# Second feed-forward product with tokens on partitions, and the first normalisation's scale and shift kept as rows

**Profiler page.** How to read it: one execution, slowest core, us unless ns; L and a number is a source line. 1 busy time by engine, 2 the same in 40 slices (tenths; PEclk the granted TensorE clock), 3 DMA queues, 4 the chain that set the end, 5 groups by cost and what they waited for, 6 DMA issues and landing times. The chain is left out here.

```text
span 1221.1 us, 19627 instructions
## 1 busy us (share of the span) xinstructions
PE 1145.4 (94%) x5353; PEld 718.5 (59%) x5353; DVE 963.8 (79%) x3409; ACT 817.2 (67%) x1346; POOL 829.5 (68%) x960
## 2 busy tenths in 40 slices
PE   6999989999999999999999999999999997679977
PEld 5888873444555555555555555555555554548966
DVE  6999974787888888888888888888888888856446
ACT  2444432566888888888888888888888875535335
POOL 4777761144677777777777777777777777657774
PEclk9999998999999999999999999999999999679679
DMA  2000005000000200200200200200110020336463
GB/s 97 2 1 2 1 1 203 1 1 0 1 1 1 102 1 1 102 1 1 102 1 1 94 9 1 78 25 1 54 55 1 1 87 1 76 88 209 153 194 88
DMA packets 43037, 56.12 MB, mean 46 GB/s; under 512 B 13702, under 2 KB 32616, under 8 KB 42929
## 3 DMA queue, kind: packets, MB, share of 16 engines
q1 hardware_dynamic: 35760, 43.05, 10.9%
q0 software_dynamic: 7168, 11.81, 3.2%
HBM read 40.94 MB, written 24.66 MB: 54 GB/s over the span
## 5 line engine op out<-in xcount | busy, mean ns | idle before, releaser
L698 PE MATMUL bank<-xt,wf 128*128 128x512 f32 x512 | 251.8, 594 | 2.4 <-DVE c_fourth L1135 1.2
L819 PE MATMUL bank<-c_second,wf 128*128 128x512 f32 x512 | 230.3, 592 | 1.4 <-DVE c_fifth L1215 1.4
L939 ACT ACTIVATE c_second<-bank,wf 128x512 f32<-128x512 f32 x256 | 168.0, 681 | 63.2 <-PE bank L698 62.8
L819 PEld LDWEIGHTS bank<-c_second,wf 128*128 128x128 f32 x512 | 96.8, 190 | 121.2 <-issue 121.2
L1441 POOL TENSOR_TENSOR c_first<-c_first 128x512 f32<-128x512 f32 x64 | 81.4, 1272 | 112.4 <-ACT c_first L988 112.4
L462 POOL TENSOR_TENSOR c_ln_rstd<-c_ln_var,mhalf 128x4 f32<-128x4 f32 x128 | 130.8, 1022 | 10.0
L1455 POOL TENSOR_TENSOR c_third<-c_third,xt 128x512 f32<-128x512 f32 x64 | 81.4, 1272 | 47.8 <-ACT c_third L1025 47.8
L698 PEld LDWEIGHTS bank<-xt,wf 128*128 128x128 f32 x512 | 82.6, 191 | 37.3 <-issue 32.4
L1479 POOL TENSOR_TENSOR c_third<-c_third,base 128x512 f32<-128x512 f32 x64 | 81.3, 1270 | 24.9 <-ACT c_third L950 18.2
L469 DVE TENSOR_SCALAR base<-bank,c_ln_mv,c_ln_rstd 128x128 f32<-128x128 f32 x256 | 87.0, 402 | 4.1 <-POOL c_ln_rstd L462 4.1
L1142 DVE TENSOR_TENSOR c_third<-bank,c_third 128x512 f32<-128x512 f32 x64 | 44.2, 691 | 56.2 <-PE bank L709 56.1
(11 more groups left out here) (231 smaller groups left out, 2777.5 us busy)
## 6 DMA issues: line engine op xcount, KB each, us to landing
contrib<-zeros SPq DMA_DIRECT2D x32, 512.0 KB, 5.3
c_first<-in_wgu SPq DMA_DIRECT2D x32, 192.0 KB
c_first<-in_wd SPq DMA_DIRECT2D x32, 96.0 KB
wf<-in_w SPq DMA_DIRECT2D x8, 258.0 KB, 2.9
wf<-in_w SPq DMA_DIRECT2D x8, 256.5 KB, 2.9
xt<-in_xt SPq DMA_DIRECT2D x8, 256.0 KB, 5.6
rows<-base SPq DMA_DIRECT2D x8, 256.0 KB, 4.0
out<-c_third SPq DMA_DIRECT2D x32, 64.0 KB
```

The lines of the kernel that those rows point to most:

```text
L698: pe.matmul(b_h[j % 2][:], k.wf1[:, g % 2, j * P:(j + 1) * P], k.xt[:, at(c)], start=True, stop=True).then_inc(hp_done, 1)
L819: mm = pe.matmul(b_g[:], k.wf2[:, g % 2, j * D:(j + 1) * D], h[:, c % 2, j, :], start=j == 0, stop=j == NF - 1)
L939: act.activation(h[:, c % 2, j, :], b_h[j % 2][:], ACT.Gelu_apprx_tanh, bias=k.wf1[:, g % 2, FF + j:FF + j + 1]).then_inc(hg_done, 1)
```

**Timings so far.**

| what | value |
| --- | --- |
| median of 3 runs (lowest to highest) | 1223.24 us (1222.23 to 1225.17) |
| profiled execution: own time, span | 1222.84 us, 1221.1 us |
| TensorE matmul busy | 1145.4 us (94%) |
| VectorE busy | 963.8 us (79%) |
| ScalarE busy | 817.2 us (67%) |
| GpSimd busy | 829.5 us (68%) |
| mean granted TensorE clock | 0.963 |
| add of a bias row to a PSUM bank by VectorE (L1142), 128x512, x64 | 691 ns each |
| gelu by ScalarE from SBUF (L950), 128x512, x64 | 630 ns each |
| shift, scale and eviction by ScalarE (L979), 128x512 | 777 ns each |
| the same by VectorE (L1271), 128x512 | 810 ns each |

**Computes.**

```python
for i in range(8):                                   # NUM_BLOCKS
    residual = x
    Q = fmap(x @ Wq[i] + bq[i]); K = fmap(x @ Wk[i] + bk[i]); value = x @ Wv[i] + bv[i]
    KV = einsum('nsh,nsh->nh', K, value); Ksum = sum(K, axis=1)
    V = Q * KV[:, None, :] / (Q * Ksum[:, None, :] + 1e-6)
    x = _ln(gelu(V @ Wo[i] + bo[i]) + residual, ln1_s[i], ln1_b[i])
    residual = x
    h = gelu(x @ W1[i] + b1[i])                      # 128 -> 512
    ff_out = gelu(h @ W2[i] + b2[i])                 # 512 -> 128
    x = _ln(ff_out + residual, ln2_s[i], ln2_b[i])
```

**Modification.** The second product now takes the hidden activations as the stationary operand, so that its result has tokens on partitions. The forward transposes of `L2` fall away. The bias of that product is a row now and is added by VectorE from PSUM; ScalarE applies gelu in place in SBUF, later in its step than before. The residual is the first normalisation's result with tokens on partitions: VectorE multiplies it by the scale row (`gain_done`), GpSimd adds the shift row (`r1_done`). ScalarE evicts the transposed copy with scale and shift. The ring of `L1` grows from two to three items.

```diff
@@ TensorE
-                    for j in range(NF):
-                        pe.wait_ge(hg_done, n * NF + j + 1)
-                        mm = pe.matmul(b_g[:], k.wf2[:, g % 2, j * D:(j + 1) * D], h[:, c % 2, j, :], start=j == 0, stop=j == NF - 1)
+                    pe.wait_ge(hg_done, n * NF + NF)
+                    for q in range(TPC):
+                        for j in range(NF):
+                            mm = pe.matmul(b_g[:, q * D:(q + 1) * D], h[:, c % 2, j, q * P:(q + 1) * P], k.wf2[:, g % 2, j * D:(j + 1) * D],
+                                           start=j == 0, stop=j == NF - 1)
                     mm.then_inc(w2_done, 1)
-                if i := item(s, A_N2):
-                    n, g, c = i
...
-                    norm_fwd(pe, k, L2, n, c)
@@ ScalarE
-                if i := item(s, A_W2):
-                    n, g, c = i
-                    act.wait_ge(w2_done, n + 1)
-                    done(act, L2.y_ready, s, A_W2 + 1)
-                    act.activation(g2[:], b_g[:], ACT.Gelu_apprx_tanh, bias=k.wf2[:, g % 2, NF * D:NF * D + 1]).then_inc(g2_done, 1)
...
                 gelu_half(s, 0)
+                if i := item(s, A_W2):
+                    n, g, c = i
+                    act.wait_ge(zb2_done, n + 1)
+                    act.activation(g2[:], g2[:], ACT.Gelu_apprx_tanh).then_inc(g2_done, 1)
+                if i := item(s, A_N1):
...
+                    act.wait_ge(L1.back_done, n + 1)
...
+                    act.activation(k.xt[:, at(c)], b_back[:], ACT.Identity, bias=k.ln1[:, g % 2, 1:2],
+                                   scale=k.ln1[:, g % 2, 0:1]).then_inc(x1_done, 1)
                 if chunk(s, 0) is None:
                     out_gelu(s)
                 gelu_half(s, 2)
@@ VectorE (after qf and kf of the same step)
+                if i := item(s, A_W2):
+                    n, g, c = i
+                    dve.wait_ge(w2_done, n + 1)
+                    done(dve, L2.y_ready, s, A_W2 + 1)
+                    dve.tensor_tensor(chunks(g2), chunks(b_g[:]), column(g, 3), ALU.add).then_inc(zb2_done, 1)
                 if i := item(s, A_N2):
                     n, g, c = i
                     norm_stats(dve, k, L2, n, c)
@@
                     dve.wait_ge(L1.back_done, n + 1)
-                    if n < NC:
-                        dve.wait_ge(copied, n + 1)
-                    dve.tensor_scalar(k.xt[:, at(c)], b_back[:], k.ln1[:, g % 2, 0:1], k.ln1[:, g % 2, 1:2],
-                                      ALU.mult, ALU.add).then_inc(x1_done, 1)
+                    dve.tensor_tensor(x1_rows(n), x1_rows(n), column(g, 4), ALU.mult).then_inc(gain_done, 1)
@@ GpSimd (ahead of qz)
+                if i := item(s, A_W1):
+                    n, g, c = i
+                    if c == 0:
+                        weights(pool, g)
+                    pool.wait_ge(gain_done, n + 1)
+                    pool.tensor_tensor(x1_rows(n), x1_rows(n), column(g, 5), ALU.add).then_inc(r1_done, 1)
@@
                     pool.wait_ge(g2_done, n + 1)
-                    done(pool, L2.fwd_done, s, A_W2 + 2)
-                    pool.tensor_tensor(L2.y[:, c % 2, :], g2[:], k.xt[:, at(c)], ALU.add).then_inc(L2.y_ready, 1)
+                    pool.wait_ge(r1_done, n + 1)
+                    done(pool, L2.xn_done, s, A_W2 + 2)
+                    pool.tensor_tensor(chunks(L2.y[:, c % 2, :]), chunks(g2), x1_rows(n), ALU.add).then_inc(L2.y_ready, 1)
                 if i := item(s, A_N2):
                     n, g, c = i
                     norm_rstd(pool, k, L2, n, c)
```

**Outcome.** The changed kernel takes 1565.85 us (median of 4 runs, 1564.61 to 1567.13) against 1223.9 us before (4 runs too): the ratio is 1.28, with a 95% interval of 1.2779 to 1.2821. It is 342 us slower. The prediction was 1234 us, in a range of 1217 to 1249 us.

What follows compares the result with a forecast made beforehand. A ring of waits through VectorE, ScalarE and GpSimd was to bound the step: 6.3 + 4.11 + 0.69 + 0.63 + some 0.1 = 11.83 us, taken as 11.85 us; over some 58 steps +11 us, so 1234 us, range 1217 to 1249 us.

Steps and rivals of the forecast that it cites:

- A step takes 11.66 us and TensorE sets the pace: In the blocks before the change, between two GpSimd residual adds: 11.66 us, TensorE running through without a gap.
- TensorE saves some 0.35 us a step: Second product about 3.5 us instead of 3.43 us plus 0.44 us of transposes, leaving TensorE about 11.3 us.
- Another ring of waits takes over: Gelu waits for VectorE's bias add, GpSimd's residual add for gelu, next rstd behind it; one turn per step, 11.83 us.
- the ring: Cycle of waits through VectorE, ScalarE and GpSimd, summed to 11.83 us, 0.17 us above the step before.
- From residual add to the next rstd: GpSimd's part of the cycle: 6.62 us, less 0.23 us of waiting and about 0.1 us more, 6.3 us.
- From rstd to the end of kf: From the start of rstd through the first normalisation, qf and kf on VectorE: 4.11 us, read before the change.
- Bias add, gelu and hand-over: VectorE's bias add 0.69 us, ScalarE's gelu from SBUF 0.63 us, handing over some 0.1 us.
- a wait of 0.23 us: Waiting shown in GpSimd's 6.62 us from residual add to next rstd, subtracted to reach 6.3 us.
- the sum: Total of the predicted cycle of waits: 11.83 us a step, raised a little to 11.85 us.
- VectorE (about 0.3 us more): VectorE's added work per step, bringing it close to a full step, as with ScalarE at about 0.7 us more.
- The forecast of a slower kernel: Whole kernel: 1234 us predicted, +11 us over some 58 undisturbed steps; chance of slower 0.73.

**Why the prediction was wrong.**

**The main cause of the measured outcome.** VectorE's operations that work from SBUF alone (`tensor_scalar` from SBUF to SBUF, `tensor_tensor` with both inputs in SBUF) stood still while GpSimd worked on its SBUF tiles, and the change made them meet. It moved the input of the second normalisation ("second norm") from PSUM to SBUF, under three GpSimd operations in a row, and put GpSimd's new add of the shift row into the gap in which the first norm had run alone. Of the step's growth from 11.66 to 17.06 us, the second norm is 3.99 us instead of 1.36 us, the first norm 3.03 us instead of 1.11 us; these two excesses are 2.63 + 1.92 = 4.55 us. The multiply with the scale row takes 1.62 us where its shortest is 0.66 us, but only a part of that 0.96 us reached the step: VectorE waited 0.59 us for rstd (the reciprocal standard deviation) behind it, and freeing the multiply as well took 24.4 us of the whole time, about 0.4 us a step.

The proof: with both norms rewritten to read rstd from PSUM, the same arithmetic in another VectorE instruction, both norms took 1.12 us and the kernel fell from 1565.85 to 1391.72 us. That it is the place of the operand and not the instruction is shown twice. The multiply, the same instruction, fell from 1.38 to 0.65 us with the scale row in PSUM. And in the kernel before, the same `tensor_scalar` with its input in SBUF instead of PSUM made the kernel 137 us slower (1360.09 us). With rstd, the scale row and the constants of three short operations all from PSUM the changed kernel came to 1319.09 us, so that 246.8 of the 342 us (72%) were gone with the computation unchanged.

The Trainium skill, page "SBUF — State Buffer", section "Who interferes with whom", says that VectorE's second pair of SBUF ports is GpSimd's pair, that the operation which comes second blocks fully, that `tensor_scalar` can take both pairs when its operands meet certain conditions, and that a VectorE operation with two SBUF inputs contends with a GpSimd operation that reads SBUF. The trace agrees: 1292 ns in the median for one `tensor_scalar` of the second norm, beside GpSimd operations of 1.26 us, and 342 ns for the same arithmetic with one tile from SBUF and rstd from PSUM.

**Step by step.**

- "A step takes 11.66 us and TensorE sets the pace": right for the kernel before, where TensorE was busy for all of the 500 us from 400 to 900 us.
- "TensorE saves some 0.35 us a step": about right in sign and a little too large, and without effect. The product took 3.69 us in the changed kernel and 3.57 us (823.68 - 820.11) in the fastest variant (rstd and the scale row from PSUM, the gelu behind the second product straight from its bank), and the 0.44 us of transposes were gone: 0.2 to 0.3 us saved. TensorE then stood idle for 3.40 us a step behind the second norm.
- "Another ring of waits takes over" (bias add, gelu, GpSimd's residual add, rstd, first norm, and the next bias add): the ring is real, but two of its terms failed, and with them the time. From residual add to the next rstd it was put at 6.3 us and took 843.30 - 834.31 = 8.99 us. From rstd to the end of kf, VectorE's operation ahead of the bias add, it was put at 4.11 us and took 832.65 - 826.24 = 6.41 us. Bias add, gelu and hand-over were put at 1.42 us and took 834.31 - 832.65 = 1.66 us. That is 17.06 us against 11.83 us. The first term grew because the statistics that the next rstd needs stand on VectorE behind the 3.99 us of the second norm: GpSimd waits 2.35 us for them, where the prediction had taken a wait of 0.23 us out of the sum. The second contains the 3.03 us of the first norm, and GpSimd's own rstd operations, 0.45 us slower than before.
- The step that failed is "VectorE (about 0.3 us more)", and in it the price of the norms: it used durations from other surroundings. 1.11 us for a norm from SBUF was read in a gap of GpSimd, and the change filled that gap; the second norm was moved to SBUF under GpSimd's operations. In its place the runs showed 4.55 us more a step for the two norms. The prediction did not lay VectorE's operations beside GpSimd's, though the trace of before shows the gap: the 1.11 us lie in the 1.73 us in which GpSimd waits for ScalarE.
- With most of the standing still gone (rstd, scale row and constants from PSUM) the ring measured 12.77 us, 0.94 us above the sum. By my estimate from that trace about half is the detour through PSUM (a copy of 0.17 us, a clamp of 0.68 us for 0.42 us), and most of the rest is 817.54 - 817.11 = 0.43 us in which the gelu waits for ScalarE, still at a gelu of the first feed-forward product, a wait that the prediction left out. So the ring by itself was somewhat undersized. The forecast of a slower kernel had the right sign mainly by luck: its mechanism is the smaller part of the 342 us, and the time missed by 332 us.
- How much of the remaining 96.5 us (1319.09 us, against 1222.55 us for the kernel before in the same series) is the ring without the cost of the detours stays open. Cutting it, in the kernel with rstd and scale row from PSUM, took the time from 1367.37 to 1275.34 us, but that also left out the bias add.

**What to carry to other kernels.**

Before work moves from PSUM to SBUF on VectorE, or an operation is given to GpSimd, lay the two engines' timelines side by side. In these runs the duration of a `tensor_scalar` or two-input `tensor_tensor` that works on SBUF alone held only for the GpSimd neighbour it was read beside (0.34 or 1.29 us for the same operation), and a train of short ones beside a train of long GpSimd operations got through at about one for each. An operand left in PSUM (here even a four-column copy of rstd) freed VectorE from this. An idle gap of GpSimd may be what makes a VectorE operation cheap, so filling it can have a price elsewhere.

**What the runs showed of the hardware that was not expected.**

- The price followed the count of operations, not their work: 0.33 us operations took up to 1.317 us each beside GpSimd operations of 1.26 us. Three of four met one beside three GpSimd operations (3.99 us in all), two of four beside two (3.03 us).
- VectorE's statistics from SBUF were not slowed: four of them took 0.87 us from 825.66 us in the kernel with rstd from PSUM, under a GpSimd multiply that began at 825.59 us, and in the changed kernel, clear of such work, one took 274 ns, four of them 0.86 us. Nor was `scalar_tensor_tensor` with one operand in PSUM, 349 ns at most over 480 operations.
- GpSimd pays as well: its 128x4 add, started during or together with VectorE's SBUF work, took 0.48 us or 0.65 us, against 0.20 us before. With the scale row and the constants of the short operations in PSUM too it was back at 0.20 us.
- TensorE's granted clock fell to 0.90 in the blocks of the changed kernel. Behind its 3.40 us of idling it was 0.50 from 824.4 to 827.0 us, the lower of its two levels, 1.2 instead of 2.4 GHz: two matmuls of the value projection took 1.92 us there, against 1.02 us before. The bias add behind the second product started when VectorE was free (832.65 us) and not when the product's span ended (826.97 + 3.86 = 830.83 us), so this was not what held the step.
